# Experts' first layer in scaled fp16 parts, and reordered steps of the first stage

### Which function is being tuned?

```python
def expert(w1e, b1e, w3e, b3e, w2e, b2e):
    h = jax.nn.silu(xt @ w1e.T + b1e) * (xt @ w3e.T + b3e)
    return h @ w2e.T + b2e
...
x = x + tanh(g_xattn[0]) * attention(_layernorm(x), ctx, ctx, mask)      # 77 context rows
x = x + tanh(g_ffn[0]) * moe(_layernorm(x))    # 8 experts, top 2, 256 -> 256; shared part of 512
x = x + tanh(g_xattn[1]) * attention_with_projections(_layernorm(x), ctx, ctx)
x = x + tanh(g_ffn[1]) * gated_ffn(_layernorm(x))    # 768 wide, int8-valued weights
```

### What was edited?

- The experts' first layer: its weights and rows are split into two fp16 parts in place of two fp32r parts. A scale per expert, a power of two taken from the mean square of its weights, multiplies the weights; rows are multiplied by 2^11; the scales are divided out at silu and at the hidden copies, and the second bias is scaled (b3c).
- The mean squares need each expert's weights once before the experts' stage: eight loads of 512 KB (load_early) and eight squares with sums on ScalarE (sum_squares), one in each step of the first stage and two in the last; one small product (mean_squares) and a few small VectorE operations (weight_scales) give the scales.
- There are three buffer pairs for the parts instead of two, and four for the raw weights instead of three; the copies are issued three units ahead instead of two.
- First stage: the two transposes of the next group (t1) use one bank and come earlier and apart from one another, n2 has a third buffer, rank comes after the first part of down, the copy of the transposed probabilities (pt_copy) moves to the end of the step before, and GpSimd computes the second rstd of the next group earlier.
- Some semaphores are merged (bias_in, offsets_done, weights_step).

```diff
+        early = Area(area_a, top).put("early", [P, 2, KD, 2 * F], F32)
         wa = Area(area_a, top)
-        wraw = [wa.put(f"wraw{p}", [P, KD, 2 * F], F32) for p in range(3)]
-        wph = [wa.put(f"wph{p}", [P, KD, 2 * F], F32R) for p in range(2)]
-        wpl = [wa.put(f"wpl{p}", [P, KD, 2 * F], F32R) for p in range(2)]
+        wraw = [wa.put(f"wraw{p}", [P, KD, 2 * F], F32) for p in range(4)]
+        wph = [wa.put(f"wph{p}", [P, KD, 2 * F], F16) for p in range(3)]
+        wpl = [wa.put(f"wpl{p}", [P, KD, 2 * F], F16) for p in range(3)]
...
-        n2, n2r = zip(*(w1.put_turned(f"n2{p}", [P, GT, D]) for p in range(2)))
+        n2, n2r = zip(*(a.put_turned(f"n2{p}", [P, GT, D]) for p, a in enumerate((w1, w1, Area(area_a + 5 * KD * 2 * F * 4, area_a + 6 * KD * 2 * F * 4)))))
...
-        xTh = [ct.put(f"xTh{p}", [P, KD * P2], F32R) for p in range(2)]
-        xTl = [ct.put(f"xTl{p}", [P, KD * P2], F32R) for p in range(2)]
+        xTh = [ct.put(f"xTh{p}", [P, KD * P2], F16) for p in range(2)]
+        xTl = [ct.put(f"xTl{p}", [P, KD * P2], F16) for p in range(2)]
...
+            def load_early(g):
+                if g > 1:
+                    sp.wait_ge(sem("norm_step"), early_of(g)[0])
+                for e in early_of(g):
+                    src = i["wexp"][e * (3 * P):e * (3 * P) + 2 * P, :].rearrange("(k p) n -> p k n", k=KD)
+                    sp.dma_start(early[:, e % 2], src).then_inc(sem("early_in"), 16)
...
             def load_weights(u):
-                at, c = tile_slot(u), u % 3
+                at = tile_slot(u)
                 e = sp.value_load(tile_expert[0:1, at:at + 1], min_val=0, max_val=NE - 1)
                 src = i["wexp"][bass.ds(e * (3 * P), 2 * P), :].rearrange("(k p) n -> p k n", k=KD)
-                if u >= 3:
-                    sp.wait_ge(sem("low_done0"), EARLY[0] + u - 2)
-                sp.dma_start(wraw[c], src).then_inc(sem(f"stage_in{c}"), 16)
+                if u >= 4:
+                    sp.wait_ge(sem("low_done0"), EARLY[0] + u - 3)
+                sp.dma_start(wraw[u % 4], src).then_inc(sem(raw_in(u)[0]), 16)
...
             def ln2_apply(g, p, tiles=range(GT)):
-                if g >= 2:
-                    act.wait_ge(sem(f"scattered{p}"), g // 2 * (2 * GT * 16))
+                if g >= 3:
+                    act.wait_ge(sem(f"scattered{1 - p}"), (g - 1) // 2 * (2 * GT * 16))
                 act.wait_ge(sem("shift1"), halves(g) if g else tiles[-1] // 2 + 1)
                 for j in tiles:
-                    act.activation(n2[p][:, j, :], x1[p][:, j, :], ACT.Identity, bias=nb2[:, j:j + 1],
+                    act.activation(n2[g % 3][:, j, :], x1[p][:, j, :], ACT.Identity, bias=nb2[:, j:j + 1],
                                    scale=rstd2[:, j:j + 1]).then_inc(sem("n2_done"), 1)
 
-            def t1_copy(g, banks=(4, 5), ks=range(KD)):
+            def t1_copy(g, banks=(6, 6), ks=range(KD)):
...
+            def sum_squares(e):
+                act.wait_ge(sem("early_in"), 16 * (e + 1 if e < NG - 2 else NE))
+                w = early[:, e % 2].rearrange("p k n -> p (k n)")
+                act.activation(w, w, ACT.Square, accum_out=wsq[:, e:e + 1]).then_inc(sem("norm_step"), 1)
...
                 silu(f, 0)
-                if g > 1:
-                    pt_copy(g)
                 if g == 3:
                     queries_copy()
                 if 4 <= g < 6:
                     outs_copy(g - 4)
                 if g == 6:
                     biases_copy()
+                if nxt and g > 1:
+                    t1_copy(g + 1, ks=(0,))
                 silu(f, 1)
                 hidden_high(f, 0)
                 logit_copy(f)
+                if nxt:
+                    t1_copy(g + 1, ks=(1,) if g > 1 else (0, 1))
+                sum_squares(g - 1)
                 silu(f, 2)
                 hidden_high(f, 1)
-                if nxt:
-                    t1_copy(g + 1, ks=(0,))
-                if nxt:
-                    t1_copy(g + 1, ks=(1,))
+                if g == NG - 1:
+                    sum_squares(g)
                 hidden_high(f, 2)
...
                 expert_high(g)
+                if nxt:
+                    pt_copy(g + 1)
...
             def weights_high(u):
-                act.wait_ge(sem(f"stage_in{u % 3}"), 16 * (EARLY[u % 3] + u // 3 + 1))
-                if u >= 2:
-                    act.wait_ge(sem("hm_done"), u - 1)
-                copy(wph[u % 2], wraw[u % 3]).then_inc(sem("high_done0"), 1)
+                at = tile_slot(u)
+                experts[u] = act.value_load(tile_expert[0:1, at:at + 1], min_val=0, max_val=NE - 1)
+                arrived, before = raw_in(u)
+                act.wait_ge(sem(arrived), 16 * (before + u // 4 + 1))
+                if u >= 3:
+                    act.wait_ge(sem("hm_done"), u - 2)
+                copy(wph[u % 3], wraw[u % 4], scale_of(wscale, experts[u])).then_inc(sem("high_done0"), 1)
...
-                copy(xTh[u % 2][:, 0:n], bank[:, 4 + u % 2, 0:n]).then_inc(sem("xTh_done"), 1)
+                copy(xTh[u % 2][:, 0:n], bank[:, 4 + u % 2, 0:n], ROW_SCALE).then_inc(sem("xTh_done"), 1)
...
-                if u + 2 < NU:
-                    weights_high(u + 2)
+                if u + 3 < NU:
+                    weights_high(u + 3)
...
             def t1(g, rows_in, ks=range(KD)):
                 pe.wait_ge(sem(f"x_in{g % 2}"), 16 * (g // 2 + 1))
-
-                if above_zero(GT * g):
-                    pe.wait_ge(sem("x1_done"), GT * g)
-
-                if above_zero(KD * (g - 1)):
-                    pe.wait_ge(sem("n2Tl_done"), KD * (g - 1))
                 for k in ks:
+                    if k:
+                        pe.wait_ge(sem("n1T_done"), KD * g + k)
+                    else:
+                        pe.wait_ge(sem("probs_done"), GT * g)
                     for j in range(GT):
-                        last = turn(bank[:, 4 + k, j * P:(j + 1) * P], rows_in[:, j, k * P:(k + 1) * P])
+                        last = turn(bank[:, 6, j * P:(j + 1) * P], rows_in[:, j, k * P:(k + 1) * P])
                     last.then_inc(sem("t1_done"), 1)
...
-            def t2(g, p, nxt):
+            def t2(g):
                 pe.wait_ge(sem("n2_done"), GT * (g + 1))
-                pe.wait_ge(sem("n1T_done"), KD * (g + 2 if nxt else g + 1))
                 pe.wait_ge(sem("x1_done"), GT * (g + 1))
                 for k in range(KD):
                     for j in range(GT):
-                        last = turn(bank[:, 4 + k, j * P:(j + 1) * P], n2r[p][:, j, k * P:(k + 1) * P])
+                        last = turn(bank[:, 4 + k, j * P:(j + 1) * P], n2r[g % 3][:, j, k * P:(k + 1) * P])
...
+            def mean_squares():
+                pe.wait_ge(sem("norm_step"), NE)
+                mm(bank[:, 6, 32:32 + NE], mean_of, wsq, start=True, stop=True).then_inc(sem("norm_step"), 1)
...
                 up(f, 0)
                 if g > 1:
                     probs_t(g)
+                if nxt and g > 1:
+                    t1(g + 1, xinr[1 - p], (0,))
                 if g == 3:
                     queries()
                 if 4 <= g < 6:
                 values(g, b, range(2))
                 values(g, b, range(2, GT))
                 gate(f)
+                if nxt:
+                    t1(g + 1, xinr[1 - p], (1,) if g > 1 else (0,))
                 up(f, 2)
+                if g == 1:
+                    t1(2, xinr[1 - p], (1,))
                 gate_back(f)
-                if nxt:
-                    t1(g + 1, xinr[1 - p], (0,))
-                if nxt:
-                    t1(g + 1, xinr[1 - p], (1,))
                 up(f, 3)
                 if nxt:
                     scores(g + 1, bn)
+                down(f, 0, 2)
                 rank(f)
-                down(f, 0, 2)
-                t2(g, p, nxt)
+                if not nxt:
+                    mean_squares()
+                t2(g)
                 down(f, 2, MS)
...
             def weights_low(u):
+                at = tile_slot(u)
+                experts[u] = dve.value_load(tile_expert[0:1, at:at + 1], min_val=0, max_val=NE - 1)
                 dve.wait_ge(sem("high_done0"), EARLY[0] + u + 1)
-                tt(wpl[u % 2], wraw[u % 3], wph[u % 2], ALU.subtract).then_inc(sem("low_done0"), 1)
+                stt(wpl[u % 3], wraw[u % 4], scale_of(wscale, experts[u]), wph[u % 3], ALU.mult, ALU.subtract)\
+                    .then_inc(sem("low_done0"), 1)
...
+            def weight_scales():
+                dve.wait_ge(sem("norm_step"), NE + 1)
+                ts(wpow, bank[:, 6, 32:32 + NE], SMALLEST, None, ALU.max).then_inc(sem("norm_step"), 1)
+                dve.wait_ge(sem("norm_step"), NE + 2)
+                bits = wpow.bitcast(I32)
+                chained(ts(bits, bits, 24, None, ALU.arith_shift_right))
+                chained(ts(bits, bits, -(2.0 ** 23), 189 * 2.0 ** 23, ALU.mult, ALU.add))
+                chained(ts(wscale, wpow, LARGEST, None, ALU.mult))
```

(82 more changed lines are left out.)

29 lines of the change are left out of this document (20 added, 9 removed).

### What did one profiled run look like?

How to read it: one execution, slowest core, us unless ns; L and a number is a source line. 1 busy time by engine, 2 the same in 40 slices (tenths; PEclk the granted TensorE clock), 3 DMA queues, 4 the chain that set the end, 5 groups by cost and what they waited for, 6 DMA issues and landing times.

```text
span 595.3 us, 12929 instructions
## 1 busy us (share of the span) xinstructions
PE 559.3 (94%) x3950; PEld 461.9 (78%) x3950; DVE 454.1 (76%) x1248; ACT 376.9 (63%) x729; POOL 254.7 (43%) x291
## 2 busy tenths in 40 slices
PE   8988999998979999999999999989889989999997
PEld 7787888986858999999999997866646546655664
DVE  6978888886635887778888873757989799877765
ACT  5776778864514877777687753255675684785643
POOL 3445665554550135545544335667644651410100
PEclk9989999999999999999999999999999999999999
DMA  8324654452237787889997837453112340200000
GB/s 241 118 88 162 213 182 166 146 181 93 99 133 241 293 252 256 285 245 272 271 290 263 285 100 279 157 205 88 42 57 72 104 127 36 72 2 35 36 37 36
DMA packets 47974, 93.15 MB, mean 156 GB/s; under 512 B 6991, under 2 KB 17307, under 8 KB 47779
## 3 DMA queue, kind: packets, MB, share of 16 engines
q1 hardware_dynamic: 39740, 74.34, 37.7%
q0 software_dynamic: 7440, 17.97, 9.9%
q10 hardware_dynamic: 726, 0.02, 0.1%
HBM read 61.32 MB, written 32.17 MB: 157 GB/s over the span
## 4 chain that ended last, share of the span: by engine, by line
PE 61%; DVE 19%; issue 6%; ACT 6%; POOL 3%; another core or an unknown queue 2%; DMA 2%; SPq 0%; ACTq 0%; DVEq 0%; POOLq 0%
PE bank L1379 12%; PE bank L1381 12%; PE bank L1380 12%; PE bank L1887 6%; PE bank L1311 5%; PE bank L1908 3%; PE bank L1910 3%; DVE st L2469 2%; DVE xa L2460 2%; DVE g3l L2546 2%; DVE sl L2541 2%; POOL yr L765 2%; PE bank L1346 1%; PE bank L1365 1%
## 5 line engine op out<-in xcount | busy, mean ns | idle before, releaser
L669 POOL DMA_INDIRECT rows_by_expert<-n,pos x64 | 64.4, 1006 | 53.0 <-DVE pos L2192 36.5
L717 POOL TENSOR_TENSOR yg<-yg,b 128x512 f32<-128x512 f32 x31 | 45.5, 1468 | 93.3 <-ACT yg L857 93.3
L765 POOL DMA_INDIRECT yr<-expert_out,out_row x64 | 65.2, 1019 | 31.6 <-issue 18.1
L1887 PE MATMUL bank<-m4Th,wint 128*128 128x512 f16 x192 | 69.1, 380 | 3.8 <-DVE sl L2541 3.3
L1379 PE MATMUL bank<-xTh,wph 128*128 128x256 f32 x248 | 72.3, 291 | 0.3 <-issue 0.2
L1381 PE MATMUL bank<-xTh,wpl 128*128 128x256 f32 x248 | 70.1, 283 | 0.0
L1380 PE MATMUL bank<-xTl,wph 128*128 128x256 f32 x248 | 70.0, 282 | 0.0
L1887 PE MATMUL bank<-m4Tl,wint 128*128 128x512 f16 x192 | 68.8, 379 | 0.0
L2362 DVE TENSOR_TENSOR wpl<-wraw,wph 128x1024 fp32r<-128x1024 f32 x40 | 49.0, 1225 | 9.9 <-ACT wph L857 9.8
L857 ACT ACTIVATE wph<-wraw 128x1024 fp32r<-128x1024 f32 x40 | 42.3, 1059 | 13.2 <-PE bank L1381 10.0
L1379 PEld LDWEIGHTS bank<-xTh,wph 128*128 128x128 f32 x248 | 47.2, 190 | 0.6 <-issue 0.6
(11 more groups left out here) (357 smaller groups left out, 1718.6 us busy)
## 6 DMA issues: line engine op xcount, KB each, us to landing
wraw<-in_wexp SPq DMA_DIRECT2D x40, 512.0 KB
xg<-rows_by_expert SPq DMA_DIRECT2D x31, 256.0 KB, 4.0
expert_out<-yg SPq DMA_DIRECT2D x31, 256.0 KB, 3.3
x_shared<-x SPq DMA_DIRECT2D x8, 512.0 KB
xa<-x_shared SPq DMA_DIRECT2D x4, 1024.0 KB
out<-ost SPq DMA_DIRECT2D x8, 512.0 KB, 2.9
xin<-in_x SPq DMA_DIRECT2D x7, 512.0 KB, 4.1
stage<-in_wexp SPq DMA_DIRECT2D x8, 256.0 KB
```

Of the source, the lines that this page charges most:

```text
L669: pool.indirect_dma_start(out=xs, out_offset=bass.IndirectOffsetOnAxis(ap=pos[p][:, k, j:j + 1], axis=0), in_=n2[p][:, j, :], in_offset=No ...
L717: pool.tensor_tensor(yg[u % 3], yg[u % 3], b2[:, bass.ds(e, 1), :].broadcast_to([P, 2, D]), ALU.add)\
L765: pool.indirect_dma_start(out=yr[:, c, k, j, :], out_offset=None, in_=ys, in_offset=bass.IndirectOffsetOnAxis(ap=out_row[:, b * GB + c, k, ...
L1887: last = mm(bank[:, at + w, :], wt[:, k, m * P:(m + 1) * P], part[c][:, k, :], start=(q == 0 and k == 0), stop=(q == 1 and k == KD - 1))
```

### How long did it take before?

| | before |
|---|---|
| median of 3 runs | 597.6 us (597.16 to 603.52) |
| profiled execution | 597.17 us, its span 595.3 us, granted clock 0.997 |
| busy: TensorE / its weight loads | 559.3 us (94%) / 461.9 us (78%) |
| busy: VectorE / ScalarE / GpSimd | 454.1 / 376.9 / 254.7 us |
| chain that ended last | TensorE 61%, VectorE 19%, issue 6%, ScalarE 6% |
| ScalarE copies wph from wraw, 128x1024, x40 | 42.3 us, mean 1059 ns |
| VectorE subtracts wpl, 128x1024, x40 | 49.0 us, mean 1225 ns |
| weight load 128x128, fp32r (xTh, wph) / fp16 (m4Th, wint) | mean 190 / 98 ns |

### What was predicted before the run?

TensorE was taken as the bound of the experts' stage. Sum: 597.6 - 8.9 - 0.5 (products) - 3 (transposes) + 0.5 (VectorE, buffers) + 1 (squares) + 0.5 (scales) = 587.2, so 587 us, 80% between 579 and 595.

### What happened to the run time?

Run time stayed within half a per cent, up by 0.47%.

| | before | after |
|---|---|---|
| median of 42 runs each | 600.32 us | 602.75 us |
| ratio | | 1.0047, 95% interval 1.0031 to 1.0062 |
| profiled execution, its span | 597.17, 595.3 us | 602.56, 600.8 us |
| granted clock | 0.997 | 0.990 |

The change made the kernel slower by half a per cent, 2.4 us by the medians. The two profiled executions lie 5.4 us apart: that of before is at the low end of its runs, that of after near its median. The prediction had set out from 597.6 us, the median of three runs that it was given; its 587 us are 0.982 of that.

What follows compares the result with a forecast made beforehand.

Steps and rivals of the forecast that it cites:

- TensorE's work: Experts' first layer: 744 products of 256 columns at 0.108 us save 8.9 us, 54 of 512 columns some 0.5 us.
- The third pair of weight buffers lets copies run ahead, so I charge 0.5 us for this.: Experts' stage: 0.5 us added, with VectorE's dearer subtractions and a unit shrinking from 4.7 to about 4.4 us.
- VectorE would be busy near 0.9 of the stage: Experts' stage: with units of about 4.4 us, VectorE is busy near 0.9 of each.
- VectorE's scaled subtractions: Experts' stage: subtractions become scaled ones, some 0.06 us dearer each, about 0.2 us a unit.
- The rival that was named: Squares and 4 MB loads delay gated copies, a microsecond or more in seven steps; VectorE bounds experts: 600 us, no separate chance.
- the 1 us that the sum charged for the squares: First stage, ScalarE: eight squares of about 1.1 us fit idle time, but two in the last step cost 1 us.
- earlier transposes: First stage: earlier transposes and copies take about half of TensorE's 3.2 and 2.9 us waits for n1T and probsT, 3 us.

### Why was the prediction wrong?

**Main cause.** The forecast was 587 us, 0.982 of the 597.6 us it set out from, with 0.70 for faster by over 1%; the change made the kernel slower, 1.0047 of before (1.0031 to 1.0062). TensorE's work did shrink nearly as forecast (products of 256 columns start 0.11 us apart, not 0.12; 8.3 us in all against 9.4), but ScalarE and VectorE, which prepare its operands in order, became the bound of the experts' stage: it went from 168.5 to 172.6 us instead of to 159.6 (168.5 - 8.9 - 0.5 + 0.5). With three costs taken out of their queues together (the scale read from a tile, the register load in the open, the copies three units ahead) the stage took 159.7 us and the kernel 0.9857 of before (0.9802 to 0.9912). That run, which leaves out each expert's own scale, is what settles it.

**The step that failed: "The third pair of weight buffers lets copies run ahead, so I charge 0.5 us for this."** This 0.5 us was the whole charge for the work of VectorE and ScalarE in the experts' stage. With the three costs below taken out, the stage fell by 12.9 us (172.6 to 159.7 us). It was argued from a busy share: VectorE would be busy near 0.9 of the stage, and that leaves room. It was busy only 137.04 of 170 us, 0.81, and TensorE waited all the same. Only VectorE's scaled subtractions were priced, at 0.06 us each, which is right for the weights' (1284 against 1224 ns). Three things were missed:

- *ScalarE's price.* Nothing was charged for its copies, though the diff gives a tile as scale to wph, silu and hTh. Each costs 90 to 95 ns more: 1149 instead of 1059, 563 instead of 474, 732 instead of 637 ns, over all units 40 x 0.090 + 62 x 0.089 + 31 x 0.095 = 12.1 us. With constants in their place, on both engines, the durations fell back to the old ones, and the kernel from 1.0047 to 0.9965 of before (0.9927 to 1.0003).
- *The register load.* The expert's number was read ahead of silu's wait before; the change reads it between silu and the weight copy, where the chain single's silu, wph, xTh, xTl runs. The gap there grew by 0.66 us. With the loads alone moved ahead of the waits a triple of units (pair, pair, single) fell from 12.29 to 11.80 us; the kernel's 1.0024 (0.9991 to 1.0056) is not clear of 1.0047.
- *Three ahead.* The third buffer pair was taken for slack. But ScalarE's queue is in order: it stood 2.96 us for the transfer of unit 3's weights with unit 2's rows behind it, TensorE stood 4.33 us, and its granted clock was down to 0.67 in the stretch behind (after a wait of 3.5 us at the same place in two other kernels it was 0.66 from 200 to 210 us in one and 1.00 in the other). With the copies two ahead alone, TensorE's wait there was 1.04 us, the granted clock behind it 1.00, the stage 168.1 us, and the kernel 0.9991 of before (0.9961 to 1.0020). The stage's number is the less certain one: a kernel with the same experts' stage as the changed one took 170.4 us for it, not 172.6. To issue a unit's row copies ahead of later units' weight copies, still three ahead, did not help: TensorE's wait fell to 1.35 us, but the weights' subtraction now stood in front of the single's sum, the triple took 12.92 us and the kernel 1.0077 of before.

**The chain, not the share.** In the old kernel ScalarE was busy 124.85 and VectorE 135.75 of 170 us, and that looked like room. But in a triple the single's sum, silu, copies and subtractions follow one another, back and forth between the two engines. The rows of the unit two on were ready (xTl ended at 324.20 us, 3.23 us after the single's silu had started) only about a microsecond before TensorE came to them, 4.4 us after that silu's start. After the change the rows were ready at 3.9 us (once 4.15) and TensorE was there at 3.3 us: hence eight waits of 0.7 to 1.0 us, which with that at unit 2 make 10.4 us.

**The rival that was named** had the right end for half of the right reason: it let VectorE take the bound and eat the gain, at 600 us, but put the rest on squares and loads in the first stage. Those cost nothing that shows: with loads and squares cut to 8 columns the kernel stayed at 1.0049 (1.0019 to 1.0079). So that half was wrong; the 1 us that the sum charged for the squares is too small for this interval to judge. And the rival names VectorE alone, where ScalarE's queue is as much in the chain, with its stand of 2.96 us for a transfer and its gap of 0.66 us in front of wph.

**The first stage: right in mechanism, gone at its end.** 3 us were forecast from earlier transposes. The waits for the copies of n1T and probsT fell from 6.1 to 2.5 us, though waits for n (3.7 us, 0.2 before) took back nearly all of that. The last group's last gate product starts at 158.03 us before and at 156.64 us after, and in all seven traces of the new first stage at 156.0 to 158.1 us, 156.8 in the mean: about 1.2 us of the 3 were won by then, measured against a single trace of before. What is clear of this scatter is the stretch from there to the experts' first product: 32.9 us before, 34.3 to 35.7 us in the seven. Two things are seen in it. The granted clock of 160 to 180 us is 0.83 in all seven and 1.00 before; in the trace of after TensorE had stood 1.6 us before it fell (0.9 us at that place before), and products of 512 columns then start 0.43 us apart instead of 0.23. And VectorE stands some microseconds for something that the profile can't name, in all kernels: before, 5.30 us in front of tile_expert, when the products of the tables were through; after, 4.01 us one step earlier, in front of rest_to, which the tables wait for, so TensorE stood 2.87 us. The four traces with this stand of TensorE have 35.4 to 35.7 us for the stretch, the three without it 34.3 or 34.4 us. What the stand of VectorE is, why it falls in different places, and whether the order of the steps moves it, was not tried.

### What carries over to other kernels?

Where engines hand operands to one another unit by unit, price each instruction that a change touches on every engine in the chain, also what looks like an option (a scale from a tile, a register load), and compare when operands are ready with when they are needed; a busy share of 0.8 says nothing of that. A deeper look-ahead on an in-order queue puts later units' transfers in front of nearer units' work: add the buffers, but issue the copies no earlier than their data has surely landed. When a bound is lifted by a few hundredths, the next one can be just as near: here only the run with all three small costs out was clearly faster than before (pairs of them were not tried).

### What was not expected of the hardware?

- A scale from a tile costs ScalarE 90 to 95 ns an instruction at 256, 512 and 1024 columns, and VectorE about 60 ns (wpl 1284 against 1224 ns, hb of a single 745 against 682 to 684 ns). Output in fp16 costs nothing: 1059 ns for wph in fp32r and in fp16.
- A register load between two ScalarE instructions opened a gap of 0.56 us where they overlapped by 0.1 us without it; moved ahead of silu's wait, it left no gap.
- The wait that the profile puts down to wpl at unit 2 was one for xTl: it ended 0.1 us after that. A wait for several semaphores has to be read with the timeline beside it.
